# Norms for pairs of chunks in the opening pass of a graph-network kernel, with a seventh chunk buffer

## Chip, cores and metric

The kernel runs on one core of one Trainium2 chip. The metric is the device time in microseconds (us), the median of the runs. The tensor input is x, [64 items, 128 rows, 512 nodes] in float32, 16 MB.

## The reference, cut to what matters

```python
xn = transpose(x, (2, 0, 1))                        # node, item, row
x_norm = xn / max(norm(xn, axis=-1), 1e-12)         # a norm for each node and item, over the 128 rows
mean_sim = einsum('nbl,mbl->nm', x_norm, x_norm) / B
# for each row of mean_sim: the 153 largest others -> mask; An = D^-1/2 (mask * mean_sim) D^-1/2
x = layernorm(x + transpose(einsum('sd,sbl->dbl', An, einsum('nbl,lo->nbo', xn, adj)) + bias))
z_l, z_g, v = (einsum('bnd,ed->bne', x, W) for W in (W_lang, W_grav, W_V))
# two causal, row-stochastic graphs from z_l (cosines) and z_g (distances), mixed by a gate
x = layernorm(x + einsum('bne,fe->bnf', einsum('bnm,bme->bne', K, v), W_O))
```

The change touches only the first three lines (the opening pass, which builds the 512 x 512 similarity S) and the sums of squares of the weights W, which are needed for their scaling to float16.

## The kernel before

**Stages.** (1) The opening pass, 0 to 102 us: x goes by once, is normalised, is stored in two float16 parts (high and low), and TensorE adds up rows 0 and 1 of S (blocks of 128 nodes). (2) TensorE adds up rows 2 and 3 of S from the stored parts, while VectorE selects the 153 largest of rows 0 and 1; the weights are scaled and multiplied. (3) From about 170 us a loop over 16 groups of 4 items does the rest, to the end.

**The opening pass.** x comes in 16 chunks of 4 items, 1 MB each: `x_chunk[c]` has 4 x 32 = 128 partitions, each with CL = 4 rows of 512 nodes, so the tile has 4 x 512 elements in a partition. A chunk lies in one of SLOTS = 6 buffers `xc`, and is asked for by SyncE once the chunk 6 before has its low parts. A norm is a sum over the 128 rows of an item, that is over its 32 partitions and the 4 rows in each, so each chunk goes through this relay, in which an arrow is a semaphore from one engine to the next:

1. ScalarE `square(c, 0)` and `square(c, 1)` (L939, L942; in chunk 0 L935, L936): two rows each, the second pair into PSUM (`pair23`, of which there is only one, so it waits for the sums of chunk c - 1).
2. VectorE `sum_squares(c)` (L1387, L1388, L1391): three adds of 512, the third waits for the second; result `ssum[c % 2]`.
3. TensorE `item_sums(c)` (L487): four fp32 products with `item_of`, which add over the partitions of an item.
4. VectorE `squared_norms(c)` (L1397), ScalarE `root(c)` (L946), VectorE `inverse_norms(c)` (L1403), ScalarE `repeat(c)` (L952), which writes each inverse norm 32 times into `rinv_rep`.
5. TensorE `spread(c)` (L496): four transposes; now each partition has the inverse norms of its item for all nodes in PSUM.
6. VectorE `normalise(c)` (L1409): two instructions of two rows each (four of one row for chunks 0 and 1), in place.
7. ScalarE `high(c, ...)` (L961), two rows at a time; GpSimd the low part, one row at a time (L406), the difference of the normalised x and its high part.
8. TensorE `rows_01(c, ., t)` (L502, L517, L523, L524): for each of the four rows ("tile") of a chunk eight matmuls for rows 0 and 1 of S.

**What sets the order.** Each engine has a list written by hand and works it off in order; semaphores only hold it up. VectorE's list is a loop with one turn for a chunk: inverse norms of c, sums of c + 1, normalise c, squared norms of c + 1. ScalarE's: repeat c, back half of high(c - 1), both squares of c + 2, front half of high(c), root of c + 1. TensorE's: spread(c + 1), two tiles of c, item_sums(c + 2), two tiles of c.

**Weights.** W_G (`w_raw[1]`) and W_L (`w_raw[0]`) are squared by ScalarE behind the last high part (L1000), W_V by ScalarE (L1025) ahead of `deviation(0)` (L1011), a step on which VectorE's selection waits, and W_O by VectorE (L1433) ahead of the selection. Then `magn` is turned by TensorE and gives all scales. Behind the pass, `cross_out` (L992) copies the cross products out of PSUM, `finish_diagonal` (L532, L533) adds them, `s_out` (L987) copies S, and `pick` (from L1439 on) selects.

Of the kernel before, what the change touches and what calls it, by code (L numbers as in the profile page):

```python
# [39 lines left out]
def build(nc, x, adj, bias, wlT, wgT, wv, woT, gate, log_sigma, out):  # L40
# [16 lines left out]
    SLOTS = 6  # L57
    assert NG % 2 == 0 and NG >= 4 and NC % 2 == 0 and NC > SLOTS + 2
# [17 lines left out]
    x_chunk = x.rearrange("(c b) (g l) n -> c (b g) l n", b=CB, g=LG)  # L76
    x_group = x.rearrange("(g b) l n -> g l b n", b=GB)
    out_group = out.rearrange("(g b) l n -> g l b n", b=GB)

    with ExitStack() as ctx:  # L80
# [22 lines left out]
        sqn = sb("sqn", [P, KB, CB])  # L103
        rinv = sb("rinv", [P, KB, CB])
# [65 lines left out]
        xc = [at(k * KIB, [CL, NODES]) for k in (128, 136, 144, 152, 176, 184)]  # L170
# [110 lines left out]
        def _(sp):  # L281
# [3 lines left out]
            for c in range(1, SLOTS):  # L285
                sp.dma_start(xc[c], x_chunk[c]).then_inc(x_loaded[c], 16)
# [81 lines left out]
        def _(pool):  # L368
            cs = s["const_steps"]
            pool.memset(ident[:], 0.0).then_inc(cs, 1)  # L370
            pool.memset(item_of[:], 1.0).then_inc(cs, 1)
            pool.memset(ones[:], 1.0).then_inc(cs, 1)
# [5 lines left out]
            pool.wait_ge(cs, 8)  # L378
# [10 lines left out]
            pool.wait_ge(cs, 9)  # L389
# [6 lines left out]
                               pattern=[[-1, P]], channel_multiplier=1).then_inc(s["picks_made"], 1)  # L396

# [72 lines left out]
        def _(pe):  # L470
# [11 lines left out]
            def item_sums(c, slot):  # L482

                pe.wait_ge(s["ssum_ready"], c + 1)
                wait(pe, s["nrm_in"], c)
# [5 lines left out]
            def spread(c, slot):  # L491
# [48 lines left out]
            def rows_01(c, slot, t, first=False, last=False):  # L540
# [4 lines left out]
            item_sums(0, 0)  # L545
            keep_warm(9)
            spread(0, 0)
            item_sums(1, 1)
            keep_warm(4)
            rows_01(0, 0, 0, first=True)  # L550
            rows_01(0, 0, 1)
            spread(1, 1)
            item_sums(2, 0)
            rows_01(0, 0, 2)
            rows_01(0, 0, 3)
            rows_01(1, 1, 0)
            spread(2, 0)
            rows_01(1, 1, 1)
            item_sums(3, 1)
            rows_01(1, 1, 2)  # L560
            rows_01(1, 1, 3)
            with pe.Fori(0, (NC - 4) // 2) as j:
                for u in (2, 3):
                    c = j * 2 + u
                    spread(c + 1, (u + 1) % 2)
                    rows_01(c, u % 2, 0)
                    rows_01(c, u % 2, 1)
                    item_sums(c + 2, u % 2)
                    rows_01(c, u % 2, 2)
                    rows_01(c, u % 2, 3)  # L570
            for c in range(NC - 2, NC):
                if c + 1 < NC:
                    spread(c + 1, (c + 1) % 2)
                for t in range(CL):
                    rows_01(c, c % 2, t, last=(c == NC - 1))
# [21 lines left out]
            for c in range(2, NC):  # L597
# [328 lines left out]
        def _(act):  # L926
# [17 lines left out]
            def root(c):  # L944
                act.wait_ge(s["nrm_in"], c + 1)
                act.activation(sqn[:], sqn[:], ACT.Sqrt).then_inc(s["nrm_ready"], 1)  # L946

            def repeat(c):

                act.wait_ge(s["rinv_made"], c + 1)  # L950
                wait(act, s["spread_ps"], c)
                act.activation(rinv_rep[:].rearrange("p k (b g) -> p (k b) g", b=CB),  # L952
                               rinv[:].rearrange("p k b -> p (k b)").unsqueeze(2).broadcast_to([P, KB * CB, LG]),
# [20 lines left out]
            for c in range(1, NC):  # L974
                repeat(c)
                high(c - 1, range(CL // 2, CL))
                if c + 2 < NC:
                    square(c + 2, 0)
                    square(c + 2, 1)
                high(c, range(0, CL // 2))  # L980
                if c + 1 < NC:
# [1159 lines left out]
```

## Time and profile before

| | |
|---|---|
| median of 3 runs | 913.67 us (913.67 to 914.61) |
| the profiled execution | 914.44 us, of which the profile's span is 912.7 |
| TensorE busy | 893.0 us, 98% of the span |
| VectorE, ScalarE, GpSimd busy | 756.7 us (83%), 576.3 (63%), 239.1 (26%) |
| granted TensorE clock, mean | 0.995 of full |
| DMA | 79.56 MB in all |

The shares are means over stages with different bounds, so they say little about one of them. Busy time of TensorE runs to the end of a matmul, which is modelled and overlaps the next; the distance between starts is the better measure of its pace.

### The profile page before, as it was taken

How to read it: one execution, taken by the hardware profiler on the slowest of the kernel's cores; microseconds unless marked ns; L12 is line 12 of the kernel's file. 1: busy time of each engine (PE TensorE's matmuls, PEld its weight loads, DVE VectorE, ACT ScalarE, POOL GpSimd, SP SyncE). 2: the span in 40 equal slices, each digit the busy share in tenths (PEclk: the TensorE clock that was granted, in tenths of full speed). 3: DMA queues.
4: the chain of work that ended last, by engine and by line, in shares of the span. 5: the costliest groups of instructions: out<-in, count | busy, mean ns of one | idle time of the engine just before them, and what ended most of it. 6: DMA issues, size and time to landing. Idle time of an engine off the chain costs nothing.

```text
span 912.7 us, 18592 instructions
## 1 busy us (share of the span) xinstructions
PE 893.0 (98%) x6706; PEld 535.5 (59%) x6706; DVE 756.7 (83%) x1743; ACT 576.3 (63%) x1067; POOL 239.1 (26%) x246
## 2 busy tenths in 40 slices
PE   8999999999999999999999999999999999999995
PEld 6777887565556565656565656555555555555452
DVE  5888588868888888888888888888888888888867
ACT  6887567795757565656666666666666656562523
POOL 3888354042212121222222222222222222220100
PEclk9999999999999999999999999999999999999998
DMA  7552320201433332323233323233333323241211
GB/s 302 189 204 102 130 93 6 87 3 36 82 81 83 80 86 75 95 71 100 64 98 67 106 57 111 55 108 56 105 60 101 63 98 68 94 65 52 59 47 47
DMA packets 105114, 79.56 MB, mean 87 GB/s; under 512 B 81904, under 2 KB 82032, under 8 KB 103152
## 3 DMA queue, kind: packets, MB, share of 16 engines
q1 hardware_dynamic: 105072, 79.02, 31.3%
q8 instruction: 24, 0.39, 0.2%
q14 instruction: 18, 0.15, 0.1%
HBM read 42.80 MB, written 16.81 MB: 65 GB/s over the span
## 4 chain that ended last, share of the span: by engine, by line
PE 89%; DVE 6%; DMA 2%; ACT 1%; issue 1%; POOL 0%; SPq 0%; DVEq 0%
PE bank L261 16%; PE bank L263 16%; PE bank L262 16%; PE pair L261 8%; PE pair L263 8%; PE pair L262 8%; PE bank L517 2%; PE bank L523 2%; PE bank L524 2%; PE pair L517 1%; PE bank L487 1%; DMA arena<-arena 1%; DMA arena<-in_x 1%; PE pair L502 1%; PE bank L502 1%
## 5 line engine op out<-in xcount | busy, mean ns | idle before, releaser
L261 PE MATMUL bank<-arena 128*128 128x512 f16 (+2 forms) x1056 | 290.4, 300 | 3.4 <-DMA arena<-arena 1.7
L262 PE MATMUL bank<-arena 128*128 128x512 f16 (+2 forms) x1056 | 291.2, 300 | 0.0
L263 PE MATMUL bank<-arena 128*128 128x512 f16 (+2 forms) x1056 | 291.1, 300 | 0.0
L438 POOL TENSOR_TENSOR arena<-arena 128x512 f16<-128x512 f32 x59 | 68.4, 1159 | 358.6 <-ACT arena L1199 314.4
L261 PE MATMUL pair<-arena 128*128 128x512 f16 (+1 forms) x400 | 150.4, 376 | 0.0
L262 PE MATMUL pair<-arena 128*128 128x512 f16 (+1 forms) x400 | 150.4, 376 | 0.0
L263 PE MATMUL pair<-arena 128*128 128x512 f16 (+1 forms) x400 | 150.3, 376 | 0.0
L261 PEld LDWEIGHTS bank<-arena 128*128 128x128 f16 x1056 | 103.3, 98 | 64.5 <-DMA arena<-arena 3.2
L263 PEld LDWEIGHTS bank<-arena 128*128 128x128 f16 x1056 | 103.3, 98 | 62.9
L262 PEld LDWEIGHTS bank<-arena 128*128 128x128 f16 x1056 | 103.3, 98 | 58.6 <-issue 0.7
L448 POOL TENSOR_TENSOR arena<-arena 128x512 f16<-128x512 f32 x56 | 64.9, 1161 | 166.0 <-ACT arena L1069 166.0
L1204 ACT ACTIVATE arena<-bank 128x512 f16<-128x512 f32 x64 | 37.9, 594 | 76.6 <-PE bank L263 75.2
L406 POOL TENSOR_TENSOR arena<-arena 128x512 f16<-128x512 f32 x64 | 72.8, 1162 | 24.5 <-ACT arena L961 24.5
L1194 ACT ACTIVATE arena<-arena,ln 128x512 f32<-128x512 f32 x64 | 51.4, 806 | 31.1 <-DVE ln L1760 31.1
L1791 DVE SCALAR_TENSOR_TENSOR arena<-bank,arena 128x512 f16<-128x512 f32 x64 | 43.7, 684 | 28.2 <-ACT arena L1204 28.2
L263 PEld LDWEIGHTS pair<-arena 128*128 128x128 f16 x400 | 39.1, 98 | 46.3
L261 PEld LDWEIGHTS pair<-arena 128*128 128x128 f16 x400 | 39.1, 98 | 46.1 <-DVE arena L1801 0.5
L262 PEld LDWEIGHTS pair<-arena 128*128 128x128 f16 x400 | 39.1, 98 | 45.7
L1219 ACT ACTIVATE arena<-arena,cf 128x128 f32<-128x128 f32 x64 | 20.4, 390 | 53.8 <-DVE cf L1870 53.1
L414 POOL TENSOR_TENSOR arena<-arena 128x256 f16<-128x256 f32 x45 | 29.7, 696 | 71.5 <-ACT arena L1112 32.0
L1199 ACT ACTIVATE arena<-arena,ln 128x512 f16<-128x512 f32 x60 | 48.0, 799 | 0.0
L1791 DVE SCALAR_TENSOR_TENSOR arena<-pair,arena 128x512 f16<-128x512 f32 x64 | 42.3, 683 | 6.7 <-ACT arena L1204 6.4
(368 smaller groups left out, 1884.4 us busy)
## 6 DMA issues: line engine op xcount, KB each, us to landing
arena<-in_x SPq DMA_DIRECT2D x32, 1024.0 KB, 5.5
out_dram<-arena SPq DMA_DIRECT2D x15, 1024.0 KB, 4.3
arena<-rn_dram SPq DMA_DIRECT2D x15, 256.0 KB, 3.9
arena<-arena SPq DMA_TRANSPOSE x74, 3.2
arena<-in_x SPq DMA_DIRECT2D x2, 512.0 KB, 4.6
arena<-in_w_grav_t SPq DMA_DIRECT2D x1, 1024.0 KB, 7.6
arena<-in_w_lang_t SPq DMA_DIRECT2D x1, 1024.0 KB, 5.3
arena<-in_w_v SPq DMA_DIRECT2D x1, 1024.0 KB, 8.1
```

What stands on the lines that cost most here:

```text
L261: pe.matmul(dst, ah, bh, start=start, stop=False)
L262: pe.matmul(dst, ah, bl, start=False, stop=False)
L263: return pe.matmul(dst, al, bh, start=False, stop=stop)
L406: pool.tensor_tensor(xn_l[:, c * CL + t, :], xc[c % SLOTS][:, t, :], xn_h[:, c * CL + t, :], ALU.subtract).then_inc(s["xn_l_ready"], 1)
L414: last = pool.tensor_tensor(dst[:, mine, :], raw[:, mine, :], hi[:, mine, :], ALU.subtract)
L438: pool.tensor_tensor(h_l[:, b, :], h[slot][:, b, :], h_h[:, b, :], ALU.subtract).then_inc(s["hl_ready"], 1)
L448: low = pool.tensor_tensor(x_l[:, b, :], x_up[:, b, :], x_h[:, b, :], ALU.subtract)
L517: mm = pe.matmul(bank[r][:, 0:NODES - r * P], xh[:, mine], xh[:, r * P:], start=begin, stop=(end and r == KB - 1))
L1194: act.activation(h[slot][:, b, :], y[:, b, :], ACT.Identity, scale=ln1[:, 3, b:b + 1], bias=ln1[:, 4, b:b + 1]).then_inc(s["h_ready"], 1)
L1199: act.activation(h_h[:, b, :], y[:, b, :], ACT.Identity, scale=ln1[:, 3, b:b + 1], bias=ln1[:, 4, b:b + 1]).then_inc(s["hh_ready"], 1)
L1204: act.activation(z_h[i][:, E_ORDER[n], :, :], bank[n][:].rearrange("p (b n) -> p b n", b=GB), ACT.Copy, scale=U_DOWN).then_inc(done, 1)
L1791: dve.scalar_tensor_tensor(z_l[i][:, e, :, :], bank[n][:].rearrange("p (b n) -> p b n", b=GB), U_DOWN, z_h[i][:, e, :, :], ALU.mult, ALU.s ...
```

## The change

x is cut in another way from chunk 2 on. Seven pairs of chunks (2 and 3, 4 and 5, ... 14 and 15) share 8 items: `x_pair` has 8 x 16 partitions with 8 rows each, and each chunk of a pair takes 4 of these rows. A norm is then a sum over both chunks, and both use one set: there are nine units (chunk 0, chunk 1, seven pairs), numbered u. `item_sums`, `squared_norms`, `root`, `inverse_norms`, `repeat` and `spread` are done for a unit and work on 8 items (32 numbers in a partition, not 16); `sum_squares` of an odd chunk adds the sums of the even one with a fourth add. `item_sums(u)` waits for the sums of both chunks. There is a seventh buffer (168 KiB, before only W_G's), and all lists are written anew. TensorE's loop is written out. VectorE does the sums of chunk 4 ahead of `normalise(2)`, and from the third pair on splits those of the chunk after next around the reciprocal.

W_V and W_O are loaded once chunks 9 and 10 have their low parts and are squared by ScalarE in its list of the last pair, W_V ahead of the front of high(15), W_O ahead of its back; W_L and W_G follow behind it. The loads of W_L and W_G come last, W_G's after chunk 13. VectorE's square of W_O and ScalarE's ahead of `deviation(0)` are gone. GpSimd makes a second `item_of` with 8 columns.

```diff
-    SLOTS = 6
...
+    SLOTS = 7
...
+    SB = 2 * CB
+    SG = P // SB
+    NS = NC // 2 - 1
+    NU = 2 + NS
...
+    x_pair = x.rearrange("(s b) (g l) n -> s (b g) l n", b=SB, g=SG)
+    def x_rows(c):
+        if c < 2:
+            return x_chunk[c]
+        return x_pair[c // 2][:, (c % 2) * CL:(c % 2 + 1) * CL, :]
+    def unit_of(c):
+        return c if c < 2 else c // 2 + 1
+    def chunks_to(u):
+        return u + 1 if u < 2 else 2 * u
+    def items_of(u):
+        return CB if u < 2 else SB
...
-        xc = [at(k * KIB, [CL, NODES]) for k in (128, 136, 144, 152, 176, 184)]
+        xc = [at(k * KIB, [CL, NODES]) for k in (144, 152, 128, 136, 176, 184, 168)]
...
-                sp.dma_start(xc[c], x_chunk[c]).then_inc(x_loaded[c], 16)
+                sp.dma_start(xc[c], x_rows(c)).then_inc(x_loaded[c], 16)
...
-                sp.dma_start(xc[c % SLOTS], x_chunk[c]).then_inc(x_loaded[c % SLOTS], 16)
-            sp.dma_start(w_raw[1], wgT.rearrange("(k p) e -> p k e", p=P)).then_inc(s["w_in1"], 16)
+                sp.dma_start(xc[c % SLOTS], x_rows(c)).then_inc(x_loaded[c % SLOTS], 16)
+            sp.wait_ge(s["xn_l_ready"], (NC - 6) * CL)
+            sp.dma_start(w_raw[2], wv.rearrange("(k p) e -> p k e", p=P)).then_inc(s["w_in2"], 16)
+            sp.wait_ge(s["xn_l_ready"], (NC - 5) * CL)
+            sp.dma_start(w_raw[3], woT.rearrange("(k p) e -> p k e", p=P)).then_inc(s["w_in3"], 16)
             sp.wait_ge(s["ssum_ready"], NC)
             sp.dma_start(w_raw[0], wlT.rearrange("(k p) e -> p k e", p=P)).then_inc(s["w_in0"], 16)
-            sp.wait_ge(s["xn_l_ready"], (NC - 3) * CL)
-            sp.dma_start(w_raw[2], wv.rearrange("(k p) e -> p k e", p=P)).then_inc(s["w_in2"], 16)
             sp.wait_ge(s["xn_l_ready"], (NC - 2) * CL)
-            sp.dma_start(w_raw[3], woT.rearrange("(k p) e -> p k e", p=P)).then_inc(s["w_in3"], 16)
+            sp.dma_start(w_raw[1], wgT.rearrange("(k p) e -> p k e", p=P)).then_inc(s["w_in1"], 16)
             sp.wait_ge(s["w_l_ready"], 1)
...
+                wait(pe, s["nrm_in"], u)
                 for k in range(KB):
-                    mm = pe.matmul(bank[7][:, k * CB:(k + 1) * CB], ssum[slot][:, k * P:(k + 1) * P], item_of[:],
-                                   start=True, stop=True)
+                    mm = pe.matmul(bank[7][:, k * n:(k + 1) * n], ssum[min(u, 1)][:, k * P:(k + 1) * P],
+                                   item_of[:] if u < 2 else item_of_pair[:], start=True, stop=True)
                 mm.then_inc(s["nrm_ps"], 1)
...
-                pe.wait_ge(s["rinv_ready"], c + 1)
-                wait(pe, s["xn_ready"], c * CL - CL)
+            def spread(u):
+                pe.wait_ge(s["rinv_ready"], u + 1)
+                if u > 1:
+                    pe.wait_ge(s["xn_ready"], chunks_to(u - 2) * CL)
                 for k in range(KB):
-                    mm = pe.transpose(bank[5 + slot][:, k * P:(k + 1) * P],
+                    mm = pe.transpose(bank[5 + u % 2][:, k * P:(k + 1) * P],
                                       rinv_rep[:, k, :], ident[:])
                 mm.then_inc(s["spread_ps"], 1)
...
+            rows_01(0, 0, first=True)
+            rows_01(0, 1)
+            spread(1)
+            rows_01(0, 2)
+            rows_01(0, 3)
+            item_sums(2)
+            rows_01(1, 0)
+            rows_01(1, 1)
+            spread(2)
+            rows_01(1, 2)
+            rows_01(1, 3)
+            for i in range(NS):
+                a, u = 2 * i + 2, i + 2
+                rows_01(a, 0)
+                if i == 0:
+                    rows_01(a, 1)
+                if u + 1 < NU:
+                    item_sums(u + 1)
+                if i:
+                    rows_01(a, 1)
+                rows_01(a, 2)
+                rows_01(a, 3)
+                if u + 1 < NU:
+                    spread(u + 1)
                 for t in range(CL):
-                    rows_01(c, c % 2, t, last=(c == NC - 1))
+                    rows_01(a + 1, t, last=(i == NS - 1))
...
                 if c == 3:
-                    pe.wait_ge(s["magn_ready"], 4)
-                    pe.wait_ge(s["magn_x"], 2)
+                    pe.wait_ge(s["magn_ready"], 5)
+                    pe.wait_ge(s["magn_x"], 1)
...
+            repeat(1)
+            high(0, range(CL // 2, CL))
+            square(3, 0)
+            high(1, range(0, CL // 2))
+            square(3, 1)
+            high(1, range(CL // 2, CL))
+            square(4, 0)
+            root(2)
+            square(4, 1)
+            repeat(2)
+            def weight_square(n, i):
+                act.wait_ge(s[f"w_in{i}"], 16)
+                if n == 0:
+                    act.wait_ge(s["consts_made"], 4)
+                    act.wait_ge(s["xn_l_ready"], (NC - 4) * CL)
+                wait(act, s["magn_ready"], n)
+                act.activation(squares, w_raw[i], ACT.Square, accum_out=magn[:, i:i + 1]).then_inc(s["magn_ready"], 1)
+            FRONT, BACK = range(0, CL // 2), range(CL // 2, CL)
+            for i in range(NS):
+                a, u = 2 * i + 2, i + 2
+                high(a, FRONT)
+                if i == 0:
+                    square(5, 0)
+                    high(a, BACK)
+                    square(5, 1)
+                    high(a + 1, FRONT)
+                    square(6, 0)
+                    root(u + 1)
+                    high(a + 1, BACK)
+                    repeat(u + 1)
+                    square(6, 1)
+                    square(7, 0)
+                    square(7, 1)
+                else:
+                    if i + 2 < NS:
+                        square(a + 4, 0)
+                    high(a, BACK)
+                    if i + 2 < NS:
+                        square(a + 4, 1)
+                    if i == NS - 1:
+                        weight_square(0, 2)
+                    if u + 1 < NU:
+                        root(u + 1)
+                    high(a + 1, FRONT)
+                    if u + 1 < NU:
+                        repeat(u + 1)
+                    if i + 2 < NS:
+                        square(a + 5, 0)
+                    if i == NS - 1:
+                        weight_square(1, 3)
+                    high(a + 1, BACK)
+                    if i + 2 < NS:
+                        square(a + 5, 1)
...
             def cross_out(r):
                 act.wait_ge(s["gram_ps"], r + 1)
-                act.wait_ge(s["spread_ps"], NC)
+                act.wait_ge(s["spread_ps"], NU)
                 act.activation(cross[:, r, :], cross_ps[r], ACT.Copy).then_inc(s["cross_out"], 1)
-            act.wait_ge(s["consts_made"], 4)
-            act.wait_ge(s["xn_l_ready"], (NC - SLOTS + 1) * CL)
-            for n, i in enumerate((1, 0)):
-                act.wait_ge(s[f"w_in{i}"], 16)
-                wait(act, s["magn_ready"], n)
-                act.activation(squares, w_raw[i], ACT.Square, accum_out=magn[:, i:i + 1]).then_inc(s["magn_ready"], 1)
+            weight_square(2, 0)
+            weight_square(3, 1)
             cross_out(0)
             cross_out(1)
-            act.wait_ge(s["magn_ready"], 2)
+            act.wait_ge(s["magn_ready"], 4)
             act.wait_ge(s["xn_l_ready"], NC * CL)
             act.wait_ge(s["gram_full"], 2)
             s_out(S[:, 0, :], bank[0][:])
...
-            act.wait_ge(s["w_in2"], 16)
-            act.wait_ge(s["magn_x"], 2)
-            act.activation(squares2, w_raw[2], ACT.Square, accum_out=magn[:, 2:3]).then_inc(s["magn_ready"], 1)
             deviation(0)
-            act.wait_ge(s["magn_ready"], 3)
...
+                sums_begun(c)
+                sums_done(c)
+            def steps_to(c):
+                return 2 * c + max(0, (c - 2) // 2)
+            def sums_begun(c):
+                low = sq[c % 2]
                 dve.wait_ge(s["sq_ready"], 2 * c + 2)
                 dve.tensor_tensor(low[:, 0, :], pair23[:, 0, :], low[:, 0, :], ALU.add).then_inc(s["half_summed"], 1)
+            def sums_done(c):
+                low = sq[c % 2]
                 dve.tensor_tensor(pair23[:, 1, :], pair23[:, 1, :], low[:, 1, :], ALU.add).then_inc(s["half_summed"], 1)
-                dve.wait_ge(s["half_summed"], 2 * c + 2)
-                wait(dve, s["nrm_ps"], c - 1)
-                dve.tensor_tensor(ssum[c % 2], pair23[:, 1, :], low[:, 0, :], ALU.add).then_inc(s["ssum_ready"], 1)
-            def squared_norms(c):
-                dve.wait_ge(s["nrm_ps"], c + 1)
-                wait(dve, s["rinv_made"], c)
-                dve.tensor_scalar(sqn[:].rearrange("p k b -> p (k b)"), bank[7][:, 0:KB * CB], NORM_EPS * NORM_EPS,
-                                  0.0, ALU.max, ALU.max, accum_out=chunk_max[:, c:c + 1]).then_inc(s["nrm_in"], 1)
-            def inverse_norms(c):
-                dve.wait_ge(s["nrm_ready"], c + 1)
-                wait(dve, s["rinv_ready"], c)
-                dve.reciprocal(rinv[:], sqn[:]).then_inc(s["rinv_made"], 1)
-            def normalise(c):
-                dve.wait_ge(s["spread_ps"], c + 1)
+                n = steps_to(c) + 2
+                dve.wait_ge(s["half_summed"], n)
+                if c < 2 or c % 2 == 0:
+                    if c == 2:
+                        dve.wait_ge(s["nrm_ps"], 1)
+                    dve.tensor_tensor(ssum[c % 2], pair23[:, 1, :], low[:, 0, :], ALU.add).then_inc(s["ssum_ready"], 1)
+                else:
+                    dve.tensor_tensor(low[:, 0, :], pair23[:, 1, :], low[:, 0, :],
+                                      ALU.add).then_inc(s["half_summed"], 1)
+                    dve.wait_ge(s["half_summed"], n + 1)
+                    dve.wait_ge(s["ssum_ready"], c)
+                    dve.wait_ge(s["nrm_ps"], unit_of(c))
+                    dve.tensor_tensor(ssum[1], low[:, 0, :], ssum[0], ALU.add).then_inc(s["ssum_ready"], 1)
...
+            def normalise(c, halves=(0, 1)):
+                u = unit_of(c)
+                dve.wait_ge(s["spread_ps"], u + 1)
                 n = 1 if c < 2 else CL // 2
-                for t in range(0, CL, n):
+                for t in range(halves[0] * CL // 2, (halves[-1] + 1) * CL // 2, n):
                     dve.scalar_tensor_tensor(xc[c % SLOTS][:, t:t + n, :], xc[c % SLOTS][:, t:t + n, :], X_HAT,
-                                             bank[5 + c % 2][:].unsqueeze(1).broadcast_to([P, n, NODES]),
+                                             bank[5 + u % 2][:].unsqueeze(1).broadcast_to([P, n, NODES]),
                                              ALU.mult, ALU.mult).then_inc(s["xn_ready"], n)
...
+            inverse_norms(1)
+            sum_squares(2)
+            normalise(1)
+            sum_squares(3)
+            squared_norms(2)
+            inverse_norms(2)
+            sum_squares(4)
+            normalise(2)
+            for i in range(NS):
+                a, u = 2 * i + 2, i + 2
+                if i == 0:
+                    normalise(a + 1, (0,))
+                    sum_squares(5)
+                    normalise(a + 1, (1,))
+                    squared_norms(u + 1)
+                    inverse_norms(u + 1)
+                    sum_squares(6)
+                else:
+                    if u + 1 < NU:
+                        sum_squares(a + 3)
+                    normalise(a + 1, (0,))
+                    normalise(a + 1, (1,))
+                    if u + 1 < NU:
+                        squared_norms(u + 1)
+                        if i + 2 < NS:
+                            sums_begun(a + 4)
+                        inverse_norms(u + 1)
+                        if i + 2 < NS:
+                            sums_done(a + 4)
+                if u + 1 < NU:
+                    normalise(a + 2)
+            dve.wait_ge(s["nrm_in"], NU)
+            dve.tensor_reduce(magn[:, 5:6], chunk_max[:, 0:NU], AX.X, ALU.max).then_inc(s["magn_x"], 1)
             dve.wait_ge(s["xn_l_ready"], NC * CL)
             dve.memset(work[:, :, NODES:], PAD).then_inc(s["work_ready"], 1)
...
-            dve.wait_ge(s["consts_made"], 4)
-            dve.wait_ge(s["w_in3"], 16)
-            dve.scalar_tensor_tensor(squares2, w_raw[3], 1.0, w_raw[3], ALU.mult, ALU.mult,
-                                     accum_out=magn[:, 3:4]).then_inc(s["magn_x"], 1)
```

## Rows read from the trace of the kernel before

**Rows 1.** Busy time in a stretch of the steady part: PE, PEld, DVE, ACT, POOL (instructions); clock, DMA, GB/s.

```profile
60.00:80.00 20.00, 20.00 (x165) 14.94 (x163) 17.70 (x30) 17.54 (x23) 17.29 (x16) 1.00 0.54 206
```

**Rows 2.** Weight loads of TensorE in order of time: start, duration, engine, line, operation.

```profile
58.38 0.97 PEld L487 LDWEIGHTS bank<-item_of,arena 128*128 128x128 f32 x8
...
59.19 0.18 PEld L502 LDWEIGHTS bank<-arena 128*128 x1
...
61.25 0.47 PEld L496 LDWEIGHTS bank<-ident,rinv_rep 128*128 128x128 f32 x4
...
63.76 0.97 PEld L487 LDWEIGHTS bank<-item_of,arena 128*128 128x128 f32 x8
```

**Rows 3.** End of the pass and start of the selection, in order of time by engine.

```profile
94.36 2.35 DVE L1409 SCALAR_TENSOR_TENSOR arena<-arena,bank 128x1024 f32<-128x1024 f32 x2 [1.88 <-PE bank L496]
...
101.43 2.29 DVE L1433 SCALAR_TENSOR_TENSOR arena<-arena 128x2048 f32<-128x2048 f32 x1
...
105.50 0.43 DVE L1439 COPY arena<-arena 128x512 f32<-128x512 f32 x1 [1.77 <-ACT arena L987]
...
109.74 0.16 DVE L1500 SCALAR_TENSOR_TENSOR guess<-guess 128x2 f32<-128x2 f32 x1 [0.27 <-ACT guess L1011]
...
95.67 2.19 ACT L961 ACTIVATE arena<-arena 128x1024 f16<-128x1024 f32 x2 [1.59 <-DVE arena L1409]
97.76 1.89 ACT L1000 ACTIVATE arena<-arena 128x2048 f32<-128x2048 f32 x1
...
102.18 0.28 ACT L992 ACTIVATE rinv_rep<-bank 128x128 f32<-128x128 f32 x1 [0.34 <-PE bank L524]
...
96.80 4.51 POOL L406 TENSOR_TENSOR arena<-arena 128x512 f16<-128x512 f32 x4 [0.36 <-ACT arena L961]
```

**Rows 4.** VectorE in order of time, chunks 2 to 4.

```profile
24.48 0.69 DVE L1391 TENSOR_TENSOR arena<-pair,arena 128x512 f32<-128x512 f32 x1
25.08 2.34 DVE L1409 SCALAR_TENSOR_TENSOR arena<-arena,bank 128x1024 f32<-128x1024 f32 x2
27.34 0.17 DVE L1397 TENSOR_SCALAR_CACHE_REDUCE sqn<-bank 128x16 f32<-128x16 f32 x1
...
28.14 0.63 DVE L1387 TENSOR_TENSOR arena<-pair,arena 128x512 f32<-128x512 f32 x1
28.69 0.69 DVE L1388 TENSOR_TENSOR pair<-pair,arena 128x512 f32<-128x512 f32 x1
29.41 0.69 DVE L1391 TENSOR_TENSOR arena<-pair,arena 128x512 f32<-128x512 f32 x1
...
35.17 2.35 DVE L1409 SCALAR_TENSOR_TENSOR arena<-arena,bank 128x1024 f32<-128x1024 f32 x2
```

**Rows 5.** The opening in order of time, chunks 1 and 3, ScalarE and VectorE.

```profile
18.05 1.04 ACT L939 ACTIVATE arena<-arena 128x1024 f32<-128x1024 f32 x1
...
18.99 1.01 ACT L942 ACTIVATE pair<-arena 128x1024 f32<-128x1024 f32 x1
...
20.18 2.48 DVE L1409 SCALAR_TENSOR_TENSOR arena<-arena,bank 128x512 f32<-128x512 f32 x4 [1.87 <-PE bank L496]
...
20.90 1.23 ACT L961 ACTIVATE arena<-arena 128x512 f16<-128x512 f32 x2 [0.91 <-DVE arena L1409]
```

**Rows 6.** The relay of a chunk's norms: squared norms, root, repeat, and a spread, in order of time.

```profile
59.48 0.17 DVE L1397 TENSOR_SCALAR_CACHE_REDUCE sqn<-bank 128x16 f32<-128x16 f32 x1 [0.44 <-PE bank L487]
...
59.69 0.22 ACT L946 ACTIVATE sqn<-sqn 128x16 f32<-128x16 f32 x1 [0.43 <-DVE sqn L1397]
...
60.23 0.63 ACT L952 ACTIVATE rinv_rep<-rinv 128x512 f32<-128x512 f32 x1 [0.32 <-DVE rinv L1403]
...
93.64 0.60 PE L496 MATMUL bank<-ident,rinv_rep 128*128 128x128 f32 x4
```

**Rows 7.** DMA issues: KB each, median us to landing.

```profile
arena<-in_w_grav_t SPq DMA_DIRECT2D x1, 1024.0 KB, 7.6
```

**Rows 8.** Busy time by stretches at the start, columns as in the first group.

```profile
12.00:14.00 2.00, 1.15 (x11) 0.91 (x9) 1.97 (x4) 0.81 (x2) 0.00 (x0) 1.00 1.02 430
...
16.00:18.00 2.00, 2.00 (x10) 1.08 (x8) 1.78 (x4) 1.68 (x5) 1.16 (x2) 0.53 0.99 393
```

More of the change, by code:

```diff
@@ L56, in build @@
     CL = L // LG
-    SLOTS = 6
-    assert NG % 2 == 0 and NG >= 4 and NC % 2 == 0 and NC > SLOTS + 2
+    SLOTS = 7
[3 more added lines that the diff above has]
+    NU = 2 + NS
+    assert NG % 2 == 0 and NG >= 4 and NC % 2 == 0 and NC == 16 and SG * SB == P
     N4 = GB * P
@@ L396, in _ @@
                                pattern=[[-1, P]], channel_multiplier=1).then_inc(s["picks_made"], 1)
+            pool.affine_select(out=item_of_pair[:], in_=item_of_pair[:], compare_op=ALU.is_ge, fill=0.0, base=0,
+                               pattern=[[-SG, SB]], channel_multiplier=1).then_inc(cs, 1)
+            pool.wait_ge(cs, 11)
+            pool.affine_select(out=item_of_pair[:], in_=item_of_pair[:], compare_op=ALU.is_ge, fill=0.0, base=SG - 1,
+                               pattern=[[SG, SB]], channel_multiplier=-1).then_inc(s["picks_made"], 1)
             for c in range(NC):
@@ L538, in turn, with rows_01 @@
                 return pe.transpose(dst, S[:, i, j * P:(j + 1) * P], ident[:])
-            def rows_01(c, slot, t, first=False, last=False):
+            def rows_01(c, t, first=False, last=False):
                 pe.wait_ge(s["xn_l_ready"], c * CL + (t + 1))
                 gram(c, (0, 1), first=first, last=last, ts=range(t, t + 1))
-            item_sums(0, 0)
+            item_sums(0)
             keep_warm(9)
-            spread(0, 0)
-            item_sums(1, 1)
+            spread(0)
+            item_sums(1)
             keep_warm(4)
[L550 to L573, printed above, removed]
+            rows_01(0, 0, first=True)
[22 more added lines that the diff above has]
+                    spread(u + 1)
                 for t in range(CL):
-                    rows_01(c, c % 2, t, last=(c == NC - 1))
+                    rows_01(a + 1, t, last=(i == NS - 1))
             gram(0, range(2, KB), first=True, ts=range(0, 2))
@@ L942, in square, with root, repeat @@
                     act.activation(pair23[:], xc[c % SLOTS][:, CL // 2:, :], ACT.Square).then_inc(s["sq_ready"], 1)
[L944 to L953, printed above, removed]
+            def root(u):
+                n = KB * items_of(u)
+                act.wait_ge(s["nrm_in"], u + 1)
+                act.activation(sqn[:, 0:n], sqn[:, 0:n], ACT.Sqrt).then_inc(s["nrm_ready"], 1)
+            def repeat(u):
+                n, times = KB * items_of(u), P // items_of(u)
+                act.wait_ge(s["rinv_made"], u + 1)
+                wait(act, s["spread_ps"], u)
+                act.activation(rinv_rep[:].rearrange("p k (b g) -> p (k b) g", g=times),
+                               rinv[:, 0:n].unsqueeze(2).broadcast_to([P, n, times]),
                                ACT.Copy).then_inc(s["rinv_ready"], 1)
@@ L973, in _ @@
             root(1)
[L974 to L981, printed above, removed]
-                    root(c + 1)
-            high(NC - 1, range(CL // 2, CL))
+            repeat(1)
+            high(0, range(CL // 2, CL))
+            square(3, 0)
+            high(1, range(0, CL // 2))
@@ new lines, in squared_norms, with inverse_norms @@
+            def squared_norms(u):
+                n = KB * items_of(u)
+                dve.wait_ge(s["nrm_ps"], u + 1)
+                wait(dve, s["rinv_made"], u)
+                dve.tensor_scalar(sqn[:, 0:n], bank[7][:, 0:n], NORM_EPS * NORM_EPS,
+                                  0.0, ALU.max, ALU.max, accum_out=chunk_max[:, u:u + 1]).then_inc(s["nrm_in"], 1)
+            def inverse_norms(u):
+                n = KB * items_of(u)
+                dve.wait_ge(s["nrm_ready"], u + 1)
+                wait(dve, s["rinv_ready"], u)
+                dve.reciprocal(rinv[:, 0:n], sqn[:, 0:n]).then_inc(s["rinv_made"], 1)
```

28 lines of the change are left out of this document (11 added, 17 removed).

## The prediction

> **What bounds the kernel now.** I read the busy shares first, then the same by stretches, then the order of time of each engine in the opening pass (0 to 102 us), since the change touches only that. From 60 to 80 us TensorE is busy for 20.00 of 20 us, VectorE for 17.70, ScalarE for 17.54, GpSimd for 17.29 [rows 1]: TensorE sets the pace there, the others are within 14% of it. What a chunk costs TensorE is seen in [rows 2]: item sums from 58.38 to 59.19 (0.81 us), then two tiles of rows 0 and 1 to 61.25 (1.03 each), then a spread and two tiles until the next item sums at 63.76. The period is 5.38; less 0.81 and 4 x 1.03 it leaves 0.45 for the spread, so nothing waits in TensorE's queue. That is not so at the start, where each chunk goes through a relay of four engines, nor at the end, where GpSimd's low parts finish at 96.80 + 4.51 = 101.31 and the first cross product is copied at 102.18 [rows 3]. Behind that point all is one train that starts from S: selection on VectorE from 105.50, the last at 4.2 us from the low parts [rows 3], rows 2 and 3 on TensorE. A shift of 101.31 is therefore a shift of the end, one for one, and the forecast is the new value of that one time.
>
> **What is removed and added.** Nine units stand in place of sixteen chunks: seven item sums and seven spreads less, 7 x (0.81 + 0.45) = 8.8 us of TensorE. That would be the gain if nothing else came next. Seven root, reciprocal and repeat sets go too (some 0.4 us of VectorE each, 0.7 of ScalarE). VectorE gets a fourth, dependent add for each odd chunk from 3 on, 0.72 each (28.69 to 29.41 is the distance of dependent adds [rows 4]).
>
> **Distances used.** First add to second 0.55, second to third 0.72, third to normalise 0.60 (24.48 to 25.08); half a normalise 1.13 (25.08 to 27.34) [rows 4]. A square or high part holds ScalarE 0.95 (18.05 to 18.99) and is done after 1.04 [rows 5]. A normalise's start to its first high part 1.31, that to the low part 1.13, a low tile 1.13 (4.51 for four) [rows 3]. Item sums to squared norms 1.10, these to root 0.21 and to repeat 0.75; a repeat takes 0.63, the spread starts some 0.06 later and the normalise 0.72 behind it (93.64 to 94.36) [rows 2, 3, 6]. Reciprocal 0.25 behind the root, root 0.15 of ScalarE: my estimates from the gaps between these rows.
>
> **The start.** Until 20.18, when normalise(1) starts, nothing changes. Before, square(3, 1) had run at 18.99; now it stands behind the front of high(1), which follows that normalise at 20.90 [rows 5], so it starts at 22.04. Sums of chunk 3: 23.08, 23.63, 24.35, 25.07, ready 25.76. Only now may item_sums(2) begin, as unit 2 is chunks 2 and 3; TensorE has had nothing since 22.05. Squared norms 26.88, root 27.09, and behind it square(4, 1) at 27.24; repeat(2) 28.19. VectorE is queued to sum chunk 4 first, 28.28 to 29.55, so normalise(2) starts at 30.15, where it started at 25.08 [rows 4]. The front of high(2) starts at 31.46, then ScalarE does square(5, 0), the back of high(2), and square(5, 1) at 34.3. VectorE has normalised the front of chunk 3 by 33.5 and waits for that square until 35.34; four adds, the back of chunk 3 at 37.95, item_sums(3) at 38.0, squared norms 39.08, root 39.30. The back of high(3) is behind the root, 39.45; repeat(3) 40.40, square(6, 1) 40.94. VectorE waits again: sums of chunk 6 from 41.98, normalise(4) at 43.86. It was 35.17 [rows 4]. **The start costs 8.7 us.** Sums wait for a square, the square for a root or a high part, those for sums, and the former bound idles in between.
>
> **The pairs.** Count from the end of normalise(a). VectorE: four adds to 2.61, normalise(a + 1) to 4.87, squared norms, one add, reciprocal 5.59, two adds to 7.09. ScalarE: root 5.08, front of high(a + 1) 5.23 to 6.18, repeat(u + 1) 6.18. So the normalise of a + 2 can start at 6.18 + 0.69 + 0.72 = 7.59 and a pair takes 7.59 + 2.26 = 9.85. VectorE alone would allow 9.35, GpSimd 8 x 1.13 = 9.0. TensorE needs 8.24 + 0.81 + 0.45 = 9.50, but its spread is queued behind four tiles, the first of which waits for a low part: the back of high(a + 1) 7.67, its low parts 8.80 to 11.05, the next chunk's first until 12.21, TensorE 12.27. Four tiles and item sums later (4.93) the spread can go, at 17.20 less the last period; so a pair after one of 9.85 takes 17.20 - 9.85 + 0.72 + 2.26 = 10.33 and the next 9.85 again. On average 10.1, against 2 x 5.38 = 10.76 before. Three pairs of 9.85 and two of 10.33: end of normalise(4) 46.12, of normalise(12) 86.48 (four of them).
>
> **The tail.** The front of high(13) is behind the last root: 86.48 + 5.23 = 91.7. GpSimd starts it at 92.84 and has no gap from then on: 12 tiles x 1.13 = 13.53, **end 106.4 against 101.31, +5.1**. The two weight squares in ScalarE's list there (1.89 and a readout, 2.08 together [rows 3]) lie under this: the front of high(15) starts at 99.6, its back at 102.7, and GpSimd needs them at 101.9 and 104.1. If GpSimd were that much ahead they would cost up to 4.2. W_G is asked for once chunk 13 is done (97.4) and lands 7.6 later [rows 7]; its square, the fourth in the list, ends at 107.9, where the cross product is ready at 107.3. TensorE has two more tiles to do first, so of these 0.5 us I take 0.2 (bounds 0 and 0.5).
>
> **What the moved squares give.** W_O's on VectorE (2.29, from 101.43) stood before an idle stretch that lasts to 105.50: nothing. W_V's on ScalarE (the 2.08 of such a square) stood before deviation(0), for which VectorE then had 0.27 us idle before 109.74 [rows 3]: at most 0.1, taken as 0. If neither had been covered, both together would be 4.3 us, kept as a rival. The seventh x transfer stands ahead of the four small ones, whose first reader comes after chunk 1; chunks from 7 on are asked for 10 us and more before their squares run: 0, and the bound is one transfer's few microseconds if a square were to wait.
>
> **The clock.** The granted clock is 0.53 of full (the 1.2 GHz level) from 16 to 18 us, with 10 matmuls in 2 us, where the steady part has 165 in 20 [rows 1, 8]: 1.65 times as long for each. It fell after TensorE had been idle for a third of the time and more (1.15 of 2 us busy from 12 to 14 [rows 8]). The new order leaves it idle from 22.05 to 25.8, longer than any gap in this pass now. If the clock is down for the next few microseconds, item_sums(2) costs 0.5 more and tiles (1, 0) and (1, 1) 0.67 each, spread(2) moves from 28.9 to 30.5 and normalise(2) from 30.15 to 31.6: +1.5. If not, 0. The Trainium skill ("TensorE: Matmul & The Clock Gate", "Part 1: The HAM clock gate") says that the throttled state is the default, that activity releases it and idleness brings it back; by that rule it would be the full +1.5, and the trace's fall at 16 us agrees. I take +1.0, as a fall is likelier than not.
>
> **Sum.** +5.1 + 0.2 + 1.0 = +6.3 on this execution's 914.44, so 920.7; the median of the runs shown is 0.77 below it: 920.0. Own bounds: pairs all 9.85 (-1.0) or all 10.33 (+1.4), start 1 us either way, clock 0 to 1.5, copy 0 to 0.5: +2.9 to +9.5, 916.6 to 923.2.
>
> **Rivals.** (1) TensorE's relief shows, as the start costs nothing: if the first relays overlap and normalise(4) still starts near 35.2, the rest alone gives 5.3 - 8.7 = -3.4: 910.3. The point from which it turns into a gain is a normalise(4) before 38.6. For it: TensorE is the bound, and all others have a tenth to spare [rows 1]. Against it: each wait above is the order of one queue, and rows give the lengths. Chance 0.17. (2) The lag comes, and the moved squares pay for it: 920.0 - 4.3 = 915.7. Against it the 0.27 idle [rows 3]. Chance 0.10. (3) The clock falls more than once (gaps near 32 to 34, 36 to 38 and 46 us too), and tiles of 1.03 x 1.65 = 1.70 then outlast GpSimd's 1.13: seven tiles late by 0.57, 4 us, so 924. For it: the fall at 16. Against it: after the second gap the spread has 3 us in hand. Chance 0.13. My forecast has 0.60.
>
> A measurement of this kernel can tell about 0.2% (1.8 us) from no change. Faster by more: nearly all of (1), 0.16. Within: its rest and most of (2), 0.09. Slower: 0.75. Leaving out (1) but for its weakest forms and the top of (3), the range is 913 to 924.5; that of the forecast alone is 916.6 to 923.2.
>
> **What would show it.** Right: normalise(2) at 30 to 32 and normalise(4) at about 44 us; TensorE idle for some 4 us after 22; pairs of 9.9 to 10.3; low parts that end at 106 to 108. Wrong: normalise(4) at 39 or before; pairs near 9.4 (VectorE alone), or of 10.8 and more (a relay that I missed); a stage behind the pass that changes in length, for instance a selection that starts well under 4.2 us after the last low part.

## The result, and the profile after

Slower by 1.15%: 924.79 us (median of 4 runs, 923.31 to 926.33) against 914.14 us, a ratio of 1.0115 with the 95% interval 1.0093 to 1.0137. The forecast was 920.0, in a range to 924.5: the sign and the place were right, the size was not. The profiled execution took 923.31 us, with a span of 921.6 (912.7 before); it was the quickest of the four, so its lines show a smaller loss (8.9 us) than the medians do (10.65).

The loss lies where it was looked for. The end of the low parts and the start of the selection, in order of time by engine, in the changed kernel (they answer to [rows 3]):

```profile
97.34 13.45 POOL L436 TENSOR_TENSOR arena<-arena 128x512 f16<-128x512 f32 x12 [1.52 <-ACT arena L997]
...
110.87 0.09 DVE L1553 MEMSET arena<- 128x32 f32 x1 [7.58 <-POOL arena L436]
114.98 0.43 DVE L1558 COPY arena<-arena 128x512 f32<-128x512 f32 x1 [4.03 <-ACT arena L1070]
...
119.22 0.16 DVE L1619 SCALAR_TENSOR_TENSOR guess<-guess 128x2 f32<-128x2 f32 x1 [0.27 <-ACT guess L1089]
```

The pass ends at 97.34 + 13.45 = 110.79, 9.48 later than before. The selection still starts 4.19 us behind it, and the idle time ahead of the first guess is still 0.27: what follows was moved as a whole. From the start of the selection to the end of the span it takes 806.6 us where it took 807.2; in the other profiles with all weight squares in place it is 806.0 to 807.5.

VectorE in order of time, at the start (it answers to [rows 4], [rows 5]):

```profile
18.47 2.48 DVE L1509 SCALAR_TENSOR_TENSOR arena<-arena,bank 128x512 f32<-128x512 f32 x4 [0.28 <-PE bank L530]
21.37 0.69 DVE L1470 TENSOR_TENSOR arena<-pair,arena 128x512 f32<-128x512 f32 x1 [0.42 <-ACT pair L976]
21.98 0.69 DVE L1474 TENSOR_TENSOR pair<-pair,arena 128x512 f32<-128x512 f32 x1
22.70 0.69 DVE L1483 TENSOR_TENSOR arena<-pair,arena 128x512 f32<-128x512 f32 x1
23.42 1.53 DVE L1488 TENSOR_TENSOR arena<-arena 128x512 f32<-128x512 f32 x1
26.94 0.19 DVE L1495 TENSOR_SCALAR_CACHE_REDUCE sqn<-bank 128x32 f32<-128x32 f32 x1 [1.99 <-PE bank L520]
...
31.35 3.48 DVE L1509 SCALAR_TENSOR_TENSOR arena<-arena,bank 128x1024 f32<-128x1024 f32 x3 [0.98 <-PE bank L530]
36.56 0.69 DVE L1470 TENSOR_TENSOR arena<-pair,arena 128x512 f32<-128x512 f32 x1 [1.73 <-ACT pair L976]
...
44.18 0.69 DVE L1470 TENSOR_TENSOR arena<-pair,arena 128x512 f32<-128x512 f32 x1 [2.03 <-ACT pair L976]
...
46.12 2.34 DVE L1509 SCALAR_TENSOR_TENSOR arena<-arena,bank 128x1024 f32<-128x1024 f32 x2
```

L1488 is the added fourth add. The three adds ahead of it take 0.69 each, the third of them waiting for a result too; it takes 1.53. What sets it apart is its operands: `arena<-arena`, both from SBUF, where the others of the stretch have one from PSUM (`pair`). The bracketed waits are the forecast's relay: on item sums, on a spread, and twice on a square. Normalise(4) starts at 46.12, not 43.86, though normalise(1) had started 1.7 us sooner than in the profile of the kernel before.

Two groups of VectorE's adds in the pass (20 to 100 us), with count, busy time and mean in ns:

```profile
L1488 DVE TENSOR_TENSOR arena<-arena 128x512 f32<-128x512 f32 x7 | 8.7, 1241 | 0.2
...
L1483 DVE TENSOR_TENSOR arena<-pair,arena 128x512 f32<-128x512 f32 x7 | 4.8, 692 | 0.2
```

TensorE's share by stretches of 2 us (PE, PEld, DVE, ACT, POOL, granted clock, DMA, GB/s; it answers to [rows 8]):

```profile
16.00:18.00 2.00, 2.00 (x17) 1.30 (x16) 1.91 (x4) 1.68 (x5) 1.16 (x2) 1.00 1.01 426
...
22.00:24.00 2.00, 0.00 (x0) 0.00 (x0) 1.93 (x4) 1.35 (x2) 2.00 (x3) 0.92 0.97 371
24.00:26.00 2.00, 0.95 (x5) 0.98 (x5) 0.95 (x1) 0.00 (x0) 1.10 (x2) 0.50 0.47 115
26.00:28.00 2.00, 2.00 (x11) 1.39 (x11) 0.55 (x3) 0.83 (x2) 0.00 (x0) 0.50 0.93 344
...
38.00:40.00 2.00, 0.00 (x0) 0.00 (x0) 1.97 (x3) 0.46 (x1) 2.00 (x3) 1.00 0.39 82
...
42.00:44.00 2.00, 2.00 (x10) 1.09 (x9) 0.15 (x1) 2.00 (x3) 1.21 (x2) 0.50 0.20 82
```

TensorE does nothing from 22 to 24 and from 38 to 40 us, and each time the clock is at its 1.2 GHz level soon after. From 16 to 18 it stayed at full speed in this execution, where it had fallen in the one of [rows 8]: that is why normalise(1) came sooner. It is not the change that did it. The same start of the kernel before kept the full clock in the profile of the last experiment below, and had normalise(1) at 18.56:

```profile
16.00:18.00 2.00, 2.00 (x16) 1.25 (x15) 1.82 (x4) 1.68 (x4) 1.16 (x2) 1.00 0.99 389
```

### The profile page after: what moved, and what is told of

It reads as the page before. It is cut to its first block, busy times and chain, and to the rows that moved or that the text cites. A ratio compares the mean times of both kernels' runs of the same rounds, so it can differ in the third digit from the quotient of the medians.

```text
span 921.6 us, 17950 instructions
## 1 busy us (share of the span) xinstructions
PE 892.4 (97%) x6622; PEld 526.0 (57%) x6622; DVE 760.3 (83%) x1727; ACT 571.4 (62%) x1055; POOL 241.8 (26%) x249
## 4 chain that ended last, share of the span: by engine, by line
PE 81%; DVE 9%; issue 3%; ACT 2%; DMA 2%; POOL 1%; SPq 1%; DVEq 0%; ACTq 0%; POOLq 0%
PE bank L283 15%; PE bank L285 15%; PE bank L284 15%; PE pair L283 8%; PE pair L285 8%; PE pair L284 8%; DMA arena<-in_x 1%; DVE arena L1509 1%; PE bank L551 1%; PE pair L551 1%; PE bank L557 1%; PE bank L558 1%; PE pair L536 1%; ACT arena L997 1%; PE bank L772 1%
```

## The experiments

Ratios are to the kernel before, timed beside each on the same chip, with 95% intervals. 0.001 is 0.91 us. The changed kernel has 1.0115.

**The fourth add with an operand from PSUM.**

```diff
-   dve.tensor_tensor(low[:, 0, :], pair23[:, 1, :], low[:, 0, :], ALU.add)
+   dve.tensor_tensor(pair23[:, 1, :], pair23[:, 1, :], low[:, 0, :], ALU.add)
...
-   dve.tensor_tensor(ssum[1], low[:, 0, :], ssum[0], ALU.add)
+   dve.tensor_tensor(ssum[1], pair23[:, 1, :], ssum[0], ALU.add)
```

> The changed kernel, with the third add of an odd chunk written to PSUM, so that the fourth reads one operand from PSUM and one from SBUF and not two from SBUF. Theory A (two SBUF operands wait for GpSimd; they took 1.53, 1.35, 0.95, 0.78, 1.65, 0.78 and 1.64 us where the other dependent adds take 0.69): all seven fall to 0.69, the pairs from 10.5 us on average to about 10.0, and the low parts end 2.7 to 4 us sooner, at 107 to 108; time 921 to 922. Theory B (the clock and the start's relays are all of it): the adds keep their length, or shorten without any effect, and the time stays at 924 to 925.

920.77 us, 1.0068 (1.0051 to 1.0085): 4.3 us less by the ratios, whose intervals lie 0.0008 apart. Between the two profiled executions it is 3.1 us (920.20 against 923.31), and the pass ends 3.1 us sooner (107.70). The seven fourth adds, and one of GpSimd's stretches of eight low tiles, which took 9.61 to 9.63 us in the changed kernel:

```profile
L1488 DVE TENSOR_TENSOR arena<-pair,arena 128x512 f32<-128x512 f32 x7 | 4.8, 691 | 0.2
```

```profile
74.02 9.18 POOL L436 TENSOR_TENSOR arena<-arena 128x512 f16<-128x512 f32 x8 [1.09 <-ACT arena L997]
```

So 1241 ns came from where the operands lie. That GpSimd has to be at work too, other lines show. The first add of chunk 0 has both operands in SBUF as well, and runs before GpSimd has any low part to make (changed kernel; GpSimd's first one starts at 14.46):

```profile
5.92 0.69 DVE L1451 TENSOR_TENSOR arena<-arena 128x512 f32<-128x512 f32 x1 [5.92 <-ACT arena L973]
```

It takes 0.69, as such an add does in all twelve profiles. The fourth add at 23.42 began while GpSimd worked on this low tile:

```profile
23.26 1.14 POOL L436 TENSOR_TENSOR arena<-arena 128x512 f16<-128x512 f32 x1
```

GpSimd's tile ends at 24.40, the add at 24.95: the 1.53 us are the rest of the tile and then, to within 0.14, the add's usual 0.69. So the engine that comes second waits for the other's instruction. This last step is read from the spans alone, and those of GpSimd are rough. Below, "contention" is this waiting. The pairs, from one normalise(a) to the next, fell from 10.50 to 10.07 us on average, against 10.04 worked out. Theory A holds.

**Idle products for the clock.**

```diff
+   pe.matmul(bank[7][:, 2 * P:3 * P], ones[:], ident[:], start=True, stop=True)   # x14 ahead of item_sums(2), x10 ahead of item_sums(3)
```

> The changed kernel, with 14 idle products (fp32, 128 columns) ahead of item_sums(2) and 10 ahead of item_sums(3) on TensorE, into an unused part of PSUM. Theory B: the granted clock stays at 1.00 between 24 and 30 and between 40 and 44 us (it was 0.50), item_sums(2) takes 0.97 and not 1.78, normalise(2) starts 1 to 2 us sooner than 31.35 and the end comes 1.5 to 2.5 us sooner: 922.5. Theory A: the clock costs nothing that TensorE's slack does not cover, and the time is within 0.5 us of the changed kernel's.

924.32 us, 1.0111 (1.0093 to 1.0129), which can't be told from the changed kernel; the two intervals are wide enough to hide the 2 us that were looked for. In its profiled execution (920.80 us, the quickest of six) the clock stayed at 1.00 in the start, normalise(2) began at 29.59 and normalise(4) at 44.18, 2 us sooner; the other five runs, at 923.48 to 925.78, have granted clocks of 0.990 to 0.993 against its 0.996. So where the clock held, the start was 2 us shorter. In the other five it was lost somewhere, and no trace shows where.

**The PSUM add and the idle products together.**

> The PSUM add and the idle products together. If the two are separate terms, their gains add: 4.5 to 6 us, low parts end near 105, 919 to 920, which leaves the order of the start and the pairs' relay, about +5 on the kernel before (the +5.1 that was worked out without clock and contention). If one hides the other: no better than the better of the two.

921.91 us, 1.0078 (1.0062 to 1.0095), no better than the PSUM add alone. Its profiled execution (919.65 us) shows the price, and one way in which the gain can be lost again. Without contention and with the clock up at the start, normalise(4) comes 24.09 us after normalise(1), where the forecast had 23.68. Then the clock falls in the second pair instead:

```profile
44.00:46.00 2.00, 0.53 (x5) 0.19 (x3) 2.00 (x3) 2.00 (x3) 0.99 (x1) 1.00 0.79 332
46.00:48.00 2.00, 1.57 (x12) 0.98 (x12) 1.93 (x4) 1.15 (x2) 2.00 (x3) 1.00 0.01 4
48.00:50.00 2.00, 2.00 (x14) 1.28 (x14) 2.00 (x5) 0.72 (x2) 1.52 (x2) 0.68 0.00 0
50.00:52.00 2.00, 2.00 (x10) 1.07 (x9) 1.97 (x4) 2.00 (x4) 0.76 (x1) 0.50 0.77 197
```

and normalise(6) waits 1.90 us for its spread, a pair of 11.45. Four profiles give the start's terms, each from normalise(1) to normalise(4):

| | clock falls | clock holds |
|---|---|---|
| fourth add from SBUF | 27.65 (changed kernel) | 25.60 |
| fourth add with PSUM | 26.55 | 24.09 |

The clock is 2.1 to 2.5 us there, contention 1.1 to 1.5. Each cell is one execution.

**The same contention in the kernel before.**

```diff
-   dve.tensor_tensor(pair23[:, 1, :], pair23[:, 1, :], low[:, 1, :], ALU.add)
+   dve.tensor_tensor(low[:, 1, :], pair23[:, 1, :], low[:, 1, :], ALU.add)
...
-   dve.tensor_tensor(ssum[c % 2], pair23[:, 1, :], low[:, 0, :], ALU.add)
+   dve.tensor_tensor(ssum[c % 2], low[:, 1, :], low[:, 0, :], ALU.add)
```

> The kernel before, with the second add of each chunk written to SBUF, so that the third has both operands in SBUF; nothing else. Theory A: the third add takes 0.8 to 1.7 us where it took 0.69, for most of the 15 chunks, with GpSimd running; each such chunk's normalise comes later, and as TensorE sets the pace with VectorE within 12% of it, the time rises by 0 to 8 us. If two SBUF operands cost nothing: 0.69 each and no change.

914.24 us, 0.9996 (0.9984 to 1.0009): no change, but the adds did lengthen:

```profile
L1391 DVE TENSOR_TENSOR arena<-arena 128x512 f32<-128x512 f32 x13 | 11.8, 911 | 0.5
```

911 ns for 692. They fit under VectorE's waits (that for item sums is 5.0 us in all before, 3.5 here), and from 56 us on a normalise still follows the last one after 5.38 us. Two of its adds took 0.69 all the same. They began just before a low tile, and the tile was the longer one, 1.62 us instead of 1.13 in this case:

```profile
17.47 0.69 DVE L1391 TENSOR_TENSOR arena<-arena 128x512 f32<-128x512 f32 x1
17.55 1.62 POOL L406 TENSOR_TENSOR arena<-arena 128x512 f16<-128x512 f32 x1 [0.84 <-ACT arena L961]
```

Here 13 adds grew by 0.22 us each, 2.8 in all, and cost nothing where TensorE sets the pace; in the changed kernel seven grew by 0.55 each, 3.8 in all, and cost 3 to 4 us, as VectorE's relay sets it there.

**The order of the start.** With the PSUM add:

```diff
 # ScalarE
 square(3, 0)
+square(3, 1)
 high(1, range(0, CL // 2))
-square(3, 1)
-high(1, range(CL // 2, CL))
 square(4, 0)
-root(2)
 square(4, 1)
+root(2)
 repeat(2)
+high(1, range(CL // 2, CL)); square(5, 0); square(5, 1)
...
+square(6, 0); square(6, 1); high(3, FRONT); root(3); repeat(3); high(3, BACK)
 # VectorE
-normalise(1); sum_squares(3)
+normalise(1, (0,)); sum_squares(3); normalise(1, (1,))
...
-normalise(3, (0,)); sum_squares(5); normalise(3, (1,)); squared_norms(3)
+sum_squares(5); normalise(3, (0,)); squared_norms(3); normalise(3, (1,))
```

On TensorE spread(2), item_sums(3) and spread(3) each stand one tile sooner.

> The PSUM add, and the start of the pass ordered anew: both squares of chunk 3 ahead of the front of high(1) on ScalarE, the sums of chunk 3 between the halves of normalise(1) on VectorE, repeat(2) straight behind root(2), both squares of chunk 6 ahead of root(3), item_sums and spread one tile sooner on TensorE. Theory C (the order of the start is most of the loss: normalise(4) at 45.16 where the kernel before has it at 35.17): normalise(2) starts near 26.5, normalise(4) near 36 to 37, and all behind it comes 7 to 9 us sooner: 912 to 914. Rival D (pairs need this time at the start whatever the order, as a pair's norms need both chunks' sums): normalise(4) stays above 42, gain under 3 us, 918 or more.

913.13 us, 0.9986 (0.9974 to 0.9997), 0.0082 or 7.5 us under the PSUM add alone (7.7 between the profiled executions). Normalise(2) starts at 27.06, and normalise(4), at 45.16 with the PSUM add alone, here:

```profile
36.65 2.34 DVE L1509 SCALAR_TENSOR_TENSOR arena<-arena,bank 128x1024 f32<-128x1024 f32 x2
```

The pair's norms are the same and need the same sums. What cost the time was the order of the lists; rival D falls.

**The relay in a pair.** With the PSUM add, ScalarE's list:

```diff
-root(u + 1)
 high(a + 1, FRONT)
+root(u + 1)
 repeat(u + 1)
-square(a + 5, 0)
 high(a + 1, BACK)
+square(a + 5, 0)
 square(a + 5, 1)
```

> The PSUM add, and in ScalarE's list of a steady pair the front of high(a + 1) ahead of the root, the repeat straight behind it, both squares of a + 5 behind the back of high(a + 1). If the relay root, high part, repeat, spread holds VectorE (idle 0.4 and 0.7 us ahead of each normalise(a + 2)), the pairs come down from 10.1 to 9.5 us, and the front of high(13) comes 1.3 us sooner: 3 to 4 us less than with the PSUM add alone, 917. If TensorE's queue holds the spread: 0 to 1 us less.

919.64 us, 1.0056 (1.0037 to 1.0076), about 1 us less, with intervals that overlap. The pairs went from 10.07 to 9.82 on average, not to 9.5: VectorE still waits 0.23 and 0.30 us for the spread in turn (0.37 and 0.70 with the PSUM add alone). Repeat and spread of one pair:

```profile
63.05 0.63 ACT L988 ACTIVATE rinv_rep<-rinv 128x512 f32<-128x512 f32 x1 [0.63 <-DVE rinv L1500]
...
63.82 0.47 PEld L530 LDWEIGHTS bank<-ident,rinv_rep 128*128 128x128 f32 x4
```

The repeat ends at 63.68 and the spread begins 0.14 us behind it (0.06 in the next pair; up to 0.33 with the PSUM add alone). So TensorE's queue holds it no longer than that, and the relay is what is left: the repeat waits 0.63 us for VectorE's reciprocal, which stands behind an add. The gain is the 0 to 1 us that was expected of TensorE's queue, but not by that mechanism.

**All three.**

> The three together (PSUM add, start, steady pair). If the terms add: normalise(4) at 36 to 37, pairs of 9.5, low parts end near 97 to 98 where the kernel before has 101.31: 910 to 911, faster than the kernel before by 0.4%. If the gain of one is another's: 912 to 914.

910.60 us, 0.9961 (0.9946 to 0.9976): faster than both kernels, as expected, though the pairs take 9.91 us here and not 9.5. The pass ends at 97.58:

```profile
86.05 4.61 DVE L1507 SCALAR_TENSOR_TENSOR arena<-arena,bank 128x1024 f32<-128x1024 f32 x4 [1.82 <-PE bank L530]
...
101.80 0.43 DVE L1557 COPY arena<-arena 128x512 f32<-128x512 f32 x1 [4.06 <-ACT arena L1068]
...
88.50 9.08 POOL L436 TENSOR_TENSOR arena<-arena 128x512 f16<-128x512 f32 x8 [0.31 <-ACT arena L997]
```

**The same with the fourth add from SBUF** (the first edit taken back).

> The new orders of the start and of the pair, but with the fourth add from two SBUF operands, as in the changed kernel. With the PSUM add this was 910.6. Theory A, on a pass without other slack: seven fourth adds of 0.8 to 1.65 us again, the pairs 0.2 to 1 us longer each, 3 to 4 us in all: 914. If the orders opened slack that covers it: 911.

915.58 us, 1.0020 (1.0008 to 1.0031), 0.0059 or 5.4 us more (4.3 between the profiled executions), and slower than the kernel before. The seven adds take 1397 ns on average. This one add decides whether the pass in its good order is a gain.

**The same with 7 idle products ahead of item_sums(2).**

> The version at 910.6 with 7 idle products on TensorE ahead of item_sums(2). Theory B in this order: the clock, at 0.50 from 24 to 26 us, stays at 1.00, normalise(2) starts near 26.2 instead of 26.9, and up to 0.7 us comes off: 909.9 to 910.6. If the fall only moves to another place of the start: no change.

911.58 us, 0.9963 (0.9950 to 0.9976), against 0.9961: nothing that can be told, though its profiled execution keeps the clock at 1.00 from 20 to 36 us. In this order a held clock is worth little: normalise(4) starts at 36.21 instead of 36.50.

**The moved squares.** The kernel before, without the sums of squares of W_V and W_O.

> The kernel before without the sums of squares of W_V on ScalarE and of W_O on VectorE (left out, not moved: their scales are then taken from 1.0). If they lay under waits, as the 0.27 us ahead of the first guess says: no change, within 0.3 us. If they were on the path (rival 2 of the prediction): up to 4.3 us less.

915.07 us, 1.0007 (0.9995 to 1.0019): no change, and at most 0.5 us of gain by the interval, where rival 2 had 4.3. Where they stood they cost nothing. (Its profile can't be set beside the others: the clock, at full speed at 16 us, falls to 0.88 from 150 to 160 us, where the kernel before has 1.00.)

## Why the prediction was wrong

- **One train behind the pass, moved squares worth nothing:** right. The pass ended 9.48 us later, the selection's start followed at the same 4.19 (so the 0.2 us for the late copy did not come), and the squares gave nothing where they were left out.
- **TensorE's 8.8 us are not the gain, the start and VectorE's relay take its place:** right, and the start was the largest part: its new order alone gave 7.5 us back.
- **The start, 8.7 us:** the lists' waits were right (24.09 from normalise(1), 23.68 worked out). The measured start took 27.65, as contention and the fallen clock came on top.
- **The fourth add, "0.72 each":** this is the step that failed. It was priced by the distance of adds that have one operand in PSUM; the new one has none and meets GpSimd. It took 1.24 on average, and with what waits behind it 3.1 us of the profiled execution and 4.3 us by the medians. The changed kernel with that one add mended is at 920.77, beside the forecast's 920.0. That it comes so close is in part luck: the clock's term was short, and a start without the fall at 16 us made up for it. The Trainium skill ("SBUF — State Buffer", "Who interferes with whom") says that a VectorE instruction with two SBUF inputs contends with a GpSimd instruction that reads SBUF, as its second input comes through the read interface they share; the lengthening on both engines here (0.69 to as much as 1.65, and 9.17 to 9.62 for eight low tiles) agrees, and so does the 0.69 of an SBUF add with GpSimd idle. I had the operands of the add in the diff and did not look at them.
- **The pairs, 10.1:** right without contention, in their alternation too (9.92, 10.27, 9.94, 10.27, 9.93 with the PSUM add); 10.50 with it.
- **The clock, +1.0:** too small for the profiled execution, where it fell twice (2.1 to 2.5 us at the start), while its stay at full speed before 18 us gave 1.7 back. Rival 3 was right that the clock would fall more than once, but it put 4 us more on it, and the 924 were reached mostly by another road, the add.
- **The tail:** 12 low tiles in a row, 13.45 us for the 13.53 worked out, and neither weight square held them up.
- **The sum for the pass:** 43.86, less 1.7, plus 0.4 (lists), 2.5 (clock) and 1.1 (contention) makes up the 46.12 of normalise(4); as these terms are the differences of the table's profiles, this shares the loss out and does not test it. Five pairs took 52.5 for 50.2; from normalise(14) to the end it was 12.2 for 12.3. The forecast's lower bound has a slip: its terms add up to +3.1, not +2.9.

What stays open is how much the clock adds to the median. In all three profiles with idle products it held through the start, in all six of the changed lists without them it fell there; but it falls in other places too, the medians show no gain, and its price is known from single profiles only.

## What to carry to other kernels

To halve a step of the engine that sets the pace is a gain only if the relay through the other engines has room; write out each engine's list with the rows' distances before counting the saved work, and mend the order where one engine's entry waits behind another engine's answer. When an instruction is added, price it by rows with the same operand places and the same neighbours at work, not only the same shape: an elementwise add of two SBUF tensors beside a busy GpSimd is another instruction than one with an operand in PSUM. The same add can be free in one schedule and cost half a per cent in the next, so a cost must be measured in the schedule that it is for.

## What the runs showed of the hardware

- An fp32 add of 512 elements on VectorE took 0.69 us with one operand in PSUM, and also with both in SBUF while GpSimd was idle. With both in SBUF and GpSimd subtracting fp32 tiles from SBUF it took 0.78 to 1.65 us, but 0.69 where it began just ahead of GpSimd's instruction, which then took 1.62 us instead of 1.13. GpSimd's eight tiles took 9.62 instead of 9.17.
- The granted clock fell after TensorE had stood idle for 2 us and more in the changed kernel. Idle time alone does not tell it, though: with the PSUM add and the idle products together TensorE was busy for 0.01 us from 30 to 32 us and the clock stayed at 1.00 until 48; with the new start it fell at 24 us after 1.17 and 1.19 us busy in the two stretches of 2 us ahead; and the same busy pattern before 16 us led to a fall in one execution (0.53 from 16 to 18 us) and to none in others (1.00). Of 65 runs of the kernel before, those with a mean clock of 0.996 took 912.68 to 913.92 us, those with 0.990 to 0.992 took 915.37 to 917.16.
- Idle products that closed two gaps kept the clock up there in the profiled executions and left the median as it was; in one of these profiles the clock fell near 48 us instead.
